# Idle-time products on TensorE ahead of two rounds of gram products in a recommendation tower

**Trace summary.** The page is one execution under the profiler, slowest core; times in us unless marked ns, Lnnn a source line. Parts: engine busy times, 40 slices in busy tenths (PEclk is TensorE's granted clock), DMA queues, the critical chain, the costliest instruction groups (busy, mean ns, idle before and its releaser), DMA issues.

```text
span 146.3 us, 4929 instructions
## 1 busy us (share of the span) xinstructions
PE 108.2 (74%) x2190; PEld 102.2 (70%) x2190; DVE 100.1 (68%) x194; ACT 39.2 (27%) x93; POOL 95.6 (65%) x103
## 2 busy tenths in 40 slices
PE   0000596577968984696999099999999879999982
PEld 0000595576857973696898099999889669999971
DVE  6399979999999989958637132070433499999510
ACT  0897000000093900000531303340741024103221
POOL 2777777778777877777777777777777778600000
PEclk9999999855797589559999857999999955999999
DMA  4959999910000045000002621014003301300000
GB/s 98 354 193 339 372 430 333 364 18 11 7 11 11 11 102 101 10 11 7 11 11 57 119 45 11 6 24 103 13 11 65 68 13 31 62 2 0 4 0 1
DMA packets 8577, 12.59 MB, mean 86 GB/s; under 512 B 2576, under 2 KB 6498, under 8 KB 8428
## 3 DMA queue, kind: packets, MB, share of 16 engines
q1 hardware_dynamic: 3943, 8.81, 18.2%
q10 hardware_dynamic: 1540, 2.67, 6.5%
q0 software_dynamic: 3072, 0.79, 4.9%
HBM read 9.73 MB, written 0.03 MB: 67 GB/s over the span
## 4 chain that ended last, share of the span: by engine, by line
PE 34%; POOL 23%; DVE 21%; issue 11%; ACT 6%; ACTq 2%; DMA 2%; DVEq 0%
POOL emb_b L288 23%; PE ps_look L676 8%; PE ps_look L621 7%; DVE onehot L462 6%; DVE pairs L473 6%; PE ps_h L621 4%; PE ps_h L676 4%; PE ps_gram L656 3%; DVE tbl L445 3%; PE ps_gram L645 3%; ACT gram L339 3%; PE ps_h L713 3%; DVE tbl L450 2%; ACTq L319 2%; PE ps_gram L621 2%
## 5 line engine op out<-in xcount | busy, mean ns | idle before, releaser
L288 POOL DMA_INDIRECT emb_b<-in_tbl,ids x96 | 95.0, 990 | 31.1 <-issue 28.6
L621 PE MATMUL ps_look<-tbl,onehot 128*128 128x96 bf16 x236 | 19.0, 248 | 22.0 <-DVE onehot L462 21.3
L339 ACT ACTIVATE gram<-ps_gram 50x400 f32<-50x400 f32 (+1 forms) x40 | 18.7, 467 | 55.3 <-PE ps_gram L645 54.5
L676 PE MATMUL ps_h<-z,w 126*128 126x128 f32 (+2 forms) x264 | 32.3, 282 | 0.0
L621 PEld LDWEIGHTS ps_look<-tbl,onehot 128*128 128x128 bf16 x236 | 16.0, 123 | 23.0 <-DVE tbl L450 16.3
L676 PEld LDWEIGHTS ps_h<-z,w 126*128 126x128 f32 (+2 forms) x264 | 31.3, 198 | 0.2
L526 DVE COPY gram<-ps_gram 38x304 f32<-38x304 f32 (+1 forms) x24 | 12.1, 504 | 21.2 <-PE ps_gram L645 20.6
L462 DVE TENSOR_SCALAR onehot<-id_all,iota_f 128x1280 bf16<-128x1280 f16 (+2 forms) x56 | 24.9, 504 | 0.6 <-PE ps_look L621 0.4
L645 PE MATMUL ps_gram<-emb_t 16*50 16x50 f32 (+1 forms) x1024 | 15.6, 227 | 7.4 <-issue 5.3
L645 PEld LDWEIGHTS ps_gram<-emb_t 16*50 16x50 f32 (+1 forms) x1024 | 13.3, 125 | 9.8 <-issue 6.3
L621 PE MATMUL ps_h<-tbl,onehot 128*128 128x96 bf16 x154 | 13.3, 259 | 3.1 <-DVE pairs L473 2.6
(11 more groups left out here) (43 smaller groups left out, 78.5 us busy)
## 6 DMA issues: line engine op xcount, KB each, us to landing
id_all<-id_scratch SPq DMA_DIRECT2D x4, 832.0 KB, 11.8
w<-in_w_slots SPq DMA_DIRECT2D x1, 2816.0 KB
emb_b<-in_tbl,ids POOLq DMA_INDIRECT x96, 2.5
tbl<-in_small_tbl ACTq DMA_DIRECT2D x2, 400.0 KB, 4.0
tbl<-in_small_tbl ACTq DMA_DIRECT2D x3, 256.0 KB, 5.2
z<-gram SPq DMA_DIRECT2D x8, 80.0 KB
w<-in_W_top SPq DMA_DIRECT2D x1, 512.0 KB, 14.2
z<-gram SPq DMA_DIRECT2D x3, 144.0 KB
```

Of the source, the lines that this page charges most:

```text
L288: pool.indirect_dma_start(out=emb_b[:, t % 2, k, 0:DIM], out_offset=None, in_=a[f"tbl_{BIG[k]}"], in_offset=bass.IndirectOffsetOnAxis(ap=i ...
L339: act.activation(samples(t, r, q, half), filled(t, q, half), ACT.Copy).then_inc(gram_out_act, 1)
L621: last = pe.matmul(look_bank(t, b)[:, 2 * PARTS * k:2 * PARTS * (k + 1)], lhsT=onehot[:, c % OH_RING, s - GROUPS[g][0], :], rhs=tbl3[:, at ...
L676: return pe.matmul(h1_at(t, c), lhsT=w1[0:r, s, c * P:(c + 1) * P], rhs=z[0:r, t % 2, s, :], start=start, stop=stop)
```

**Starting point.**

- time, median of 3: 148.59 us (147.77 to 148.95)
- profiled execution: 148.16 us, span 146.3 us
- mean granted TensorE clock: 0.872
- PE busy: 108.2 us (74%)
- DVE busy: 100.1 us (68%)
- ACT busy: 39.2 us (27%)
- POOL busy: 95.6 us (65%)
- chain that ended last: PE 34%, POOL 23%, DVE 21%, issue 11%, ACT 6%
- last reduction of the dots on DVE: from 136.34 us, 0.97 us long
- last `flip` on PE: from 139.08 us, 0.27 us long

**Reference program.**

```
e = jnp.stack([tbl_f[ids[:, f]] for f in range(50)], axis=1)   # 512 x 50 x 16
gram = jnp.einsum('bid,bjd->bij', e, e)
z = gram[:, I, J]                                               # 1225 pairs i < j
h = jnp.concatenate([z, dense_ctx], axis=1)                     # 512 x 1241
h = jnp.maximum(h @ W_top1 + b_top1, 0.0)                       # 512
h = jnp.maximum(h @ W_top2 + b_top2, 0.0)                       # 256
y = h @ W_top3
```

**Modification.** Twenty products of `w1` with itself, 128 x 128 by 128 x 128 in float32, are put into TensorE's stream at two places. They go to the bank `ps_look[0]`, after the lookups have been read from it; nobody reads what they write. Ahead of `gram_round(1, 0)` four run at once and five after the fourth of tile 1's five transposes; ahead of `gram_round(2, 0)` eight run at once and three after the second of tile 2's three early transposes.

```diff
@@ -601,6 +601,11 @@
         @block.tensor
         def _(pe):
 
+
+            def fill(n):
+                for _ in range(n):
+                    pe.matmul(ps_look[0][:, 0:P], lhsT=w1[:, 0, 0:P], rhs=w1[:, 0, 0:P], start=True, stop=True)
+
             def look(t, g):
@@ -756,6 +761,10 @@
             for g in range(len(GROUPS)):
                 look(3, g)
             first(0, 0)
+            pe.wait_ge(pairs_ok, len(BANKS) * TILES)
+            fill(4)
+            pe.wait_ge(turned, TURNED[1] - 1)
+            fill(5)
 
             gram_round(1, 0)
             first(0, 1)
@@ -763,6 +772,9 @@
             first(0, 2)
             first(0, 3)
 
+            fill(8)
+            pe.wait_ge(turned, TURNED[2] - 1)
+            fill(3)
             gram_round(2, 0)
             second(0)
             first(1, 0)
```

**Estimate beforehand.** The prediction took rows gathered by GpSimd to set the start of the late gram products, cancelling an earlier TensorE. 148.59 us, less about 0.4 for an earlier low-clock stretch, gave 148.2 us, range 146.9 to 149.3.

**Outcome.** Run time went up by 2.3%.

The changed kernel takes 151.94 us, median of 4 runs (150.68 to 152.85), the kernel before 148.77 us (147.77 to 150.40): a ratio of 1.023, 95% interval 1.0124 to 1.0337. It is slower by some 3.2 us. Now and then an execution of any of these kernels takes over 1.5% longer than the fastest of its kernel; the medians of this document count every run, and the ratios compare the others. The profiled execution took 151.76 us, with a span of 149.9 us and a mean granted clock of 0.908 (before: 0.872). So in the two profiles the mean clock is higher after the change, and time was lost all the same.

The account below looks back on a forecast made before the run.

Parts of the forecast that it names:

- The step that failed: Late gram products: TensorE, 1.8 us earlier, idles about 2.3 us instead of 0.52 and starts them at the same time.
- The sum: Whole kernel: 148.59 us, less about 0.4 for a low-clock stretch that comes and ends earlier, is 148.2 us.
- The price of a product, 0.24 us: Both places: eight products take 1.95 us at full clock, so one takes about 0.24 us.
- Nine products at the first place push the round of tile 1 back by 0.9 us: Ahead of tile 1's gram round: nine products take 2.2 us in a 1.23 us gap; the second gap absorbs the shift.
- The clock stays up behind the second place: Second layer, behind tile 2's round: 1.95 us instead of 3.72 if the clock holds; TensorE leaves the stage 1.8 us earlier.
- An earlier TensorE would only idle longer ahead of the late gram products: At 113.87 us: rows gathered by GpSimd set the start, so the 1.8 us gain is lost; idle about 2.3 us.
- The rival for a slower end: Late gram products: time-shifted moves of z meet their gathers; 1.5 us more, 150.1 us; slower by over 1% given 0.10.

Follow-up runs that it names:

- the second place alone: Changed kernel without the nine products at the first place, the eleven ahead of the round of tile 2 kept: 148.68 us, ratio 0.9966 to the kernel before.
- the whole-block shift: Changed kernel, all twenty full products kept, plus 44 one-element products at the start of TensorE's stream, 256 added instructions in all: 150.04 us, ratio 1.0097.

**Why the prediction was wrong.**

The prediction was 148.2 us with a range of 146.9 to 149.3 us; the kernel took 151.94 us.

The step that failed is the one that made the time come out level: that TensorE, if anything early, would wait for rows ahead of the late gram products (those of the fields of tile 2 that come last) and start them at the same time as before. They began at 118.08 us in place of 113.87 us, 4.21 us later, with no wait for rows. The sum counted the added products as work in idle time and put the loading of their instructions at nothing.

The main cause of the measured outcome is none of the prediction's terms: it is where the loading of TensorE's instructions makes it wait. The twenty added products are 80 instructions, and they shift all that follows against the 16 KB blocks in which TensorE's instructions are loaded. A block then ends three matmuls ahead of the end of the second gram round of tile 3. TensorE stood there for 1.92 us with no wait of the program to account for it. Twenty products of a single element, put at the start of the stream where TensorE has nothing to do, made the kernel before slower by 2.4% (1.7 to 3.1%), with a stall of 1.89 us at the same matmul; the change itself made it slower by 2.3% (1.2 to 3.4%). Eleven such products, or 64 (a whole block), did not make it slower: ratios 0.9987 and 0.9956.

**How the stall becomes 3.2 us.** Set the two profiled executions side by side. The second gram round of tile 3 began 1.33 us later than before. With the stall of 1.92 us in it, the 40 product matmuls behind it began 3.17 us later, and at a clock of 0.57 they took 6.34 in place of 4.71 us. Less the 0.52 us that the kernel before had waited for rows, the late gram products began 4.21 us later. Their own stall is 0.72 us longer (1.58 for 0.86 us), but the matmuls of that group took about 1.6 us less, at a clock of 1.00 in 116 to 120 us where it was 0.64. So they ended some 3.3 us later. The product matmuls behind them were faster too (4.94 for 5.69 us), and that brought nothing. The late products' results go through `z`, those transfers were issued 3.6 us later than before (126.1 for 122.5 us), and TensorE waited 0.79 us for them. The span is 3.6 us longer.

The low clock is thus mostly moved and not added: before it stood inside and behind the late gram products, after the change in part ahead of them. That the stall brought it forward is not shown. In the kernel with all twenty full products and 44 tiny ones the same 40 matmuls took 6.34 us with no stall ahead of them. The 1.33 us of lateness ahead of the stall is not shown to be the change's either: the kernel with eleven tiny products was 1.44 us late at that round in its profile, and its time was level with before (ratio 0.9987).

**The price of a product, 0.24 us.** Right: eleven took 2.62 us. It did not matter, since cutting the products to one element left the kernel as slow (152.75 us, ratio 1.0245).

**Nine products at the first place push the round of tile 1 back by 0.9 us.** Not in this profile: the work ahead of them ended earlier, they ran from 65.99 to 68.24 us, and the round began 0.38 us earlier than before. The eleven at the second place started earlier too and ended at 82.29 us, and the last transpose of tile 2 came 0.78 us later; so 2.81 us stayed idle where 0.5 us had been forecast. In the kernel with 44 tiny products more, the work ahead ended as in the kernel before (67.45 for 67.47 us), and there the round was pushed back, by 0.69 us.

**The clock stays up behind the second place.** It did not in the changed kernel: 0.50 in 85 to 88 us, and the second layer took 3.78 us. It did where the products ended just ahead of the round, in the run with all twenty and 44 tiny products more: clock 1.00 and 2.05 us. With the second place alone the products ended 1.27 us ahead of the round, and the second layer took 3.63 us. That products can hold the clock up was right, their timing by the other trace was not. Whoever fills idle time with a fixed number of products depends on when the idle time begins, and that was 1.3 us earlier in the profile of the changed kernel than in the one before.

**An earlier TensorE would only idle longer ahead of the late gram products.** Not tested: in no profile did it come there earlier than before. In the one of the kernel with 64 tiny products it came there at the same time (113.43 for 113.35 us) and idled 1.98 us, since the rows landed later. But the argument was used one way only. The slack was 0.52 us in the trace that was read, and with a stall of 1.92 us behind the last gram round TensorE was late by far more than that.

**The rival for a slower end** was that transfers of z meet the gathers that the late gram products wait for, 1.5 us. The changed kernel did not wait for rows there, so this did not hold it up. The last transpose of tile 2 did come 0.78 us later, but the kernel with twenty tiny products lost as much with its round of tile 2 at 84.13 us, ahead of that of the kernel before.

What should have been seen: the trace of before already had a stall of 0.86 us with "issue" as its reason inside the late gram products, eight matmuls ahead of their end. The prediction had no term for it. Counting 256 instructions at a time back from it, one could have asked where the other block ends lie and where 80 more would put them.

The Trainium skill states that the sequencer fetches the next block while it executes the current one and that the cost of crossing is mostly hidden ("Runtime: NRT & Kernel Launch", Instruction fetch mechanics). The traces agree in part. In the kernel before, counted back 512 instructions from the late stall, a block ends behind the 32nd of the 40 product matmuls, and no gap stands there; with eleven tiny products it ends behind the tenth, with a gap of 0.52 us. Where a block is nearly all narrow gram matmuls the traces do not agree: 1.92 us were in the open.

**What stays open.** The kernel with all twenty full products and the whole-block shift was still 1% slower than before (0.35 to 1.6%), while one-element products with the same shift were not. Its profile shows another stall of 0.99 us in the first gram round of tile 1; whether that, the low clock of its 40 product matmuls, or the first place's work makes the 1% was not taken apart. The second place alone had a ratio of 0.9966, so it is not the second place by itself. Open too is why some block ends in narrow matmuls cost nothing: the one that lies 256 instructions ahead of the late stall shows no gap in the kernel before or in the changed one.

**What to carry to other kernels.**

Adding instructions to a TensorE stream can cost time even where the engine idles: it moves the ends of the instruction blocks for everything behind it. Before crediting or blaming added work, count the instructions between "issue" gaps inside runs of narrow matmuls, and test with the same number of one-element products at the start of the stream, and with a whole block of them. Block ends hurt here behind bursts of narrow matmuls about as long as a block. To shift a stream by a few instructions is cheap to try, though none of the shifts tried here made the kernel clearly faster than it was.

**What the runs showed of the hardware.**

- Stalls of 0.52 to 1.92 us in the middle of matmuls, always behind a number of TensorE instructions that differs from the others by a multiple of 256 (15 stalls in eight traces). The place of the late one followed the number of instructions added (8, 30, 48 and again 8 matmuls ahead of the end for 0, 44, 80 and 256).
- At each of them a 16 KB packet of the instruction queue had landed 1.29 to 1.54 us before TensorE went on.
- A burst of 256 narrow instructions lasts 1.84 us when it isn't interrupted, and does not hide the loading of a block: 1.92 us of stall in the changed kernel.
- In the changed kernel the clock was 1.00 in 108 to 112 us, with 1.51 us of narrow matmuls and then the stall of 1.92 us in it, and 0.57 in 112 to 116 us; 40 matmuls took 6.34 in place of 4.71 us. With all twenty full products and 44 tiny ones they took 6.34 us too, with no such stall.
- After products that ended 2.81 us ahead of the next work the clock was 0.50 in 85 to 88 us; where they ended just ahead of it, it was 1.00 from 82 to 92 us.
- A float32 product of one element took 0.057 us in a row of twenty (1.13 us), a full one 0.24 us (2.62 us for eleven).
